# Two streams of sections on five engines: from strict turns to a written order with shorter sections

### What does this kernel compute?

```python
x = _layernorm(x + _L0_attn_ref(x, ...))   # top-96 sparse attention, 8 heads: index scores, top_k, gather, softmax
x = _layernorm(x + _L0_ffn_ref(x, ...))    # 16 experts, 4 chosen per token, and a shared one
x = _layernorm(x + _L1_attn_ref(x, ...))   # selective scan: 256 channels x 16 states along 512 tokens
x = _layernorm(x + _L1_ffn_ref(x, ...))    # 8 experts, 1 chosen per token, with a capacity
```

### What was edited?

A step may now hold marks, `yield PART`, ahead of most waits for another engine; about 80 places in the programs get one. What lies between two yields is a section. `streams` no longer takes turns: each engine has a list in ORDER, whose numbers say how many sections of the first stream to write, then how many of the second, and so on, until both have ended. The instructions that compute, the waits and the buffers are as before; helpers that hold a mark are called with `yield from`. LAG, `idle` and `begun` go. VectorE's list has 322 numbers, for 562 sections of the first stream and 466 of the second; TensorE's has 286, for 539 and 384. `both` stays for the end of an attention beside the keys of the next one.

```diff
-        def idle(steps):
-            for _ in range(steps):
-                yield
+        def phase(steps):
+
+            for part in steps:
+                if part is not PART:
+                    return
+                yield PART
+            yield END
 
         def both(first, second):
 
             while True:
-                ended = [next(g, "end") == "end" for g in (first, second)]
-                if all(ended):
+                ended = 0
+                for steps in (first, second):
+                    for part in phase(steps):
+                        if part is END:
+                            ended += 1
+                        else:
+                            yield PART
+                    yield PART
+                if ended == 2:
                     return
                 yield
 
-        def streams(first_keys, keys, tiles, merges, rest, begun=0):
+        def streams(order, first_keys, keys, tiles, merges, rest):
...
             def first():
-                yield from idle(begun)
                 yield from first_keys
                 yield from attention(0)
...
             def second():
-                yield from idle(LAG)
                 yield from keys(1)
...
-            for _ in both(first(), second()):
-                pass
+            turns = first(), second()
+            for k, sections in enumerate(order):
+                for _ in range(sections):
+                    next(turns[k % 2], END)
...
                     def local_turn(g):
+                        yield PART
                         pe.wait_ge(pl_ok.sem, pl_ok.at(b, 2 * i + g + 1))
...
-                    local_turn(0)
+                    yield from local_turn(0)
                     local_scores(1)
                     yield
...
                     if n >= 2:
+                        yield PART
                         dve.wait_ge(ysum.sem, ysum.at(b, 2 * (n - 1)))
...
-LAG = 7
+PART, END = "part", "end"
+
+ORDER = {
...
+    "gpsimd": (
+        5, 4, 71, 65, 72, 62, 60, 57, 63, 63),
+    "vector": (
+        3, 3, 2, 1, 6, 5, 1, 2, 7, 1, 8, 3, 5, 4, 3, 3, 1, 6, 2, 5, 1, 2, 3, 3, 11, 1, 11, 3, 3, 7, 4, 8, 3,
...
+        2, 2, 1, 1, 1, 3, 1, 1, 2, 1, 2, 3, 8, 1, 3, 1, 1, 2, 1, 1, 1, 56),
+}
```

More of the change, by code:

```diff
@@ L452, in attention @@
                 for _ in range(NT * TILE_PHASES - 1):
-                    next(tile_phases)
+                    yield from phase(tile_phases)
                     yield
@@ L607, in sync_program @@
             sp.dma_start(W[:, later:], w128[:, later:]).then_inc(s_later, 16)
-            streams(keys(0), keys, tiles, merges, rest)
+            streams(ORDER["sync"], keys(0), keys, tiles, merges, rest)
             sp.wait_ge(out_stored.sem, out_stored.at(B - 1, 1))
@@ L766, in tiles @@
                     yield
-                    local_turn(0)
+                    yield from local_turn(0)
                     local_scores(1)
                     yield
-                    local_out(0)
+                    yield from local_out(0)
                     if i >= 1:
-                        merge_turn(b, i - 1)
-                    local_turn(1)
-                    local_rows(0)
+                        yield from merge_turn(b, i - 1)
+                    yield from local_turn(1)
+                    yield from local_rows(0)
                     yield
@@ L801, in tiles @@
                     if i >= 1:
-                        merge_out(b, i - 1)
-                    local_out(1)
+                        yield from merge_out(b, i - 1)
+                    yield from local_out(1)
                     if i < NT - 1:
@@ L806, in tiles @@
                             index_scores(i + 1, h, h)
-                    local_rows(1)
+                    yield from local_rows(1)
                     yield
@@ L811, in tiles @@
                     for c in range(4):
-                        pick(c)
+                        yield from pick(c)
                         if c == 0 and i < NT - 1:
                             for h in range(2, 4):
+                                yield PART
                                 pe.wait_ge(ix_relu.sem, ix_relu.at(b, 4 * i + 3 + h))
@@ L856, in merges @@
                     pe.wait_ge(proj_sb.sem, proj_sb.at(following[b], 3))
-                merge_turn(b, NT - 1)
-                merge_out(b, NT - 1)
+                yield from merge_turn(b, NT - 1)
+                yield from merge_out(b, NT - 1)
                 yield
@@ L976, in top1_out @@
                        start=True, stop=True).then_inc(e_ps.sem, e_ps.up(b))
-                top1_out(0)
-                top1_out(1)
+                yield from top1_out(0)
+                yield from top1_out(1)
+                yield PART
                 pe.wait_ge(mk_ok.sem, mk_ok.at(b, 1))
@@ L1000, in rest @@
                 yield
-                top1_out(2)
+                yield from top1_out(2)
                 yield
                 for u in range(3, 6):
-                    top1_out(u)
+                    yield from top1_out(u)
                 yield
                 for u in range(6, 8):
-                    top1_out(u)
+                    yield from top1_out(u)
                 yield
@@ L1014, in tensor_program @@
             first_keys = keys(0)
-            next(first_keys)
+            for _ in phase(first_keys):
+                pass
             pe.wait_ge(s_load, 48)
@@ L1024, in tensor_program @@
             m.then_inc(s_setp, 1)
-            next(first_keys)
+            for _ in phase(first_keys):
+                pass
             pe.wait_ge(set_v.sem, set_v.at("setup", SET_VEC))
             pe.wait_ge(s_seta, 3)
-            streams(first_keys, keys, tiles, merges, rest, begun=2)
+            streams(ORDER["tensor"], first_keys, keys, tiles, merges, rest)
         def scalar_program(act):
@@ L1075, in tiles @@
                         for h in range(NIH):
-                            index_relu(0, h, h)
+                            yield from index_relu(0, h, h)
+                    yield PART
                     act.wait_ge(q_ps.sem, q_ps.at(b, i + 1))
@@ L1123, in local_keys @@
                         A(own.PLT2[:, :, :].rearrange("p a c -> p (a c)"), own.bank[1][:, :], ACT.Copy).then_inc(pt_sb.sem, pt_sb.up(b))
-                    local_probs(0)
+                    yield from local_probs(0)
                     yield
-                    local_keys(0)
-                    local_probs(1)
+                    yield from local_keys(0)
+                    yield from local_probs(1)
                     yield
@@ L1131, in tiles @@
                     if i >= 1:
+                        yield PART
                         act.wait_ge(oT_ps.sem, oT_ps.at(b, i))
                         A(own.OT[:, :, :].rearrange("p a c -> p (a c)"), own.bank[3][:, 0:256], ACT.Copy).then_inc(oT_sb.sem, oT_sb.up(b))
-                    local_keys(1)
+                    yield from local_keys(1)
                     yield
                     def spread_query():
+                        yield PART
                         act.wait_ge(qt_ok.sem, qt_ok.at(b, i + 1))
@@ L1146, in tiles @@
                     if not spread_by_dve(b, i):
-                        spread_query()
+                        yield from spread_query()
                     if i < NT - 1:
                         for h in range(2):
-                            index_relu(i + 1, h, h)
+                            yield from index_relu(i + 1, h, h)
                     yield
@@ L1156, in tiles @@
                             for h in range(2, 4):
-                                index_relu(i + 1, h, h - 2)
+                                yield from index_relu(i + 1, h, h - 2)
+                        yield PART
                         act.wait_ge(oh_used.sem, oh_used.at(b, round_of(i, c + 1, 0)))
@@ L1297, in rest @@
                         if n >= 2:
+                            if j == 0:
+                                yield PART
                             act.wait_ge(scan_ok.sem, scan_ok.at(b, n - 1))
@@ L1335, in scalar_program @@
             act.preload_act_table_set("natural_log_exp_and_others")
-            next(first_keys)
+            for _ in phase(first_keys):
+                pass
             act.wait_ge(set_v.sem, set_v.at("setup", SET_VEC))
-            streams(first_keys, keys, tiles, merges, rest, begun=2)
+            streams(ORDER["scalar"], first_keys, keys, tiles, merges, rest)
         def gpsimd_program(pool):
@@ L1381, in gpsimd_program @@
             pool.wait_ge(s_seta, 3)
-            streams(keys(0), keys, tiles, merges, rest)
+            streams(ORDER["gpsimd"], keys(0), keys, tiles, merges, rest)
         def vector_program(dve):
@@ L1523, in tiles @@
                         split_table(b)
-                        index_sum(0)
+                        yield from index_sum(0)
                         top8(0, 0)
@@ L1555, in tiles @@
                     if i >= 1:
-                        merge_b(b, i - 1)
```

(35 more changed lines are left out.)

### What did one profiled run look like?

The page is one execution under the profiler, slowest core; times in us unless marked ns, Lnnn a source line. Parts: engine busy times, 40 slices in busy tenths (PEclk is TensorE's granted clock), DMA queues, the critical chain, the costliest instruction groups (busy, mean ns, idle before and its releaser), DMA issues.

```text
span 1395.5 us, 29228 instructions
## 1 busy us (share of the span) xinstructions
PE 893.8 (64%) x11808; PEld 552.5 (40%) x11808; DVE 1001.3 (72%) x2274; ACT 584.5 (42%) x1299; POOL 45.1 (3%) x40
## 2 busy tenths in 40 slices
PE   4765666766767876457666585547657843656665
PEld 2444445555554543324444353424434422212322
DVE  5355565666447674999758476599957659999985
ACT  3543344433434648243232566535215884531200
POOL 0000000000000100000000110000001210000000
PEclk8677878788878887689856798758968976667786
DMA  4111110111012112043010401214203211532300
GB/s 145 31 34 38 41 48 10 36 37 41 11 40 60 43 44 67 20 114 88 10 31 9 100 3 39 64 42 118 66 5 69 62 62 45 153 74 61 91 8 8
DMA packets 85078, 72.20 MB, mean 52 GB/s; under 512 B 24784, under 2 KB 63696, under 8 KB 84752
## 3 DMA queue, kind: packets, MB, share of 16 engines
q1 hardware_dynamic: 84944, 70.34, 19.4%
HBM read 66.51 MB, written 3.80 MB: 50 GB/s over the span
## 4 chain that ended last, share of the span: by engine, by line
DVE 23%; PE 11%; issue 7%; ACT 7%; DMA 2%; SPq 1%; DVEq 0%; POOL 0%; ACTq 0%; POOLq 0%
DVE SG L1806 5%; DVE Y L1893 2%; DVE XP L1813 2%; DVE CV L1813 2%; PE bank L616 2%; DVE big L1797 1%; SPq L553 1%; PE bank L900 1%; PE bank L794 1%; DVE big L1784 1%; PE bank L975 1%; PE bank L949 1%; DVE stats L1651 1%; PE bank L890 1%; ACT SG L1214 1%
## 5 line engine op out<-in xcount | busy, mean ns | idle before, releaser
L794 PE MATMUL bank<-onehot,tparts 128*32 128x256 bf16 x3840 | 152.0, 325 | 90.3 <-DVE onehot L1590 90.3
L794 PEld LDWEIGHTS bank<-onehot,tparts 128*32 128x32 bf16 x3840 | 121.7, 114 | 132.4 <-issue 120.2
L1299 ACT ACTIVATE big<-DEL,Aneg 128x512 f32<-128x512 f32 x128 | 84.9, 713 | 170.9 <-DVE SG L1806 141.0
L1806 DVE TENSOR_TENSOR_SCAN SG<-big 128x512 f32<-128x512 f32 x128 | 149.3, 1208 | 1.5
L949 PE MATMUL bank<-XP,CO 128*128 128x512 f32 x128 | 89.4, 836 | 50.6 <-DVE XP L1813 50.5
L949 PE MATMUL bank<-CV,CO 128*128 128x512 f32 x128 | 81.4, 770 | 45.7 <-DVE CV L1813 45.7
L1543 DVE TENSOR_REDUCE ml<-bank 128x2 f32<-128x384 f32 (+1 forms) x64 | 33.8, 569 | 101.8 <-PE bank L730 58.8
L1161 ACT ACTIVATE GT<-bank 128x256 f32<-128x256 f32 x64 | 24.6, 384 | 159.6 <-PE bank L794 159.4
L828 PE MATMUL bank<-GT,QBD 128*32 128x32 f32 x3072 | 60.2, 214 | 45.7 <-DVE G L1600 33.6
L1590 DVE TENSOR_SCALAR onehot<-ib,CO 128x1024 bf16<-128x1024 f16 x160 | 74.4, 507 | 17.1 <-PE bank L794 15.6
L1106 ACT ACTIVATE relu_s<-bank,nml 128x192 f32<-128x192 f32 (+1 forms) x128 | 53.0, 426 | 69.7 <-DVE nml L1548 69.7
(11 more groups left out here) (288 smaller groups left out, 1840.8 us busy)
## 6 DMA issues: line engine op xcount, KB each, us to landing
BC<-bc_rows SPq DMA_DIRECT2D x128, 256.0 KB, 4.3
ib<-idx_rows SPq DMA_DIRECT2D x64, 256.0 KB, 4.2
rows_bounce<-RO SPq DMA_DIRECT2D x256, 8.5 KB
big<-comb_rows SPq DMA_DIRECT2D x16, 256.0 KB, 5.1
big<-comb_rows SPq DMA_DIRECT2D x8, 512.0 KB, 8.0
W<-w SPq DMA_DIRECT2D x1, 2818.0 KB, 15.3
RB<-rows_bounce SPq DMA_DIRECT2D x16, 136.0 KB, 2.2
X<-x SPq DMA_DIRECT2D x4, 256.0 KB, 2.9
```

The source lines that it names most:

```text
L794: m = mm(own.bank[3 - c % 2][32 * bb:32 * bb + 32, 256 * kind:256 * kind + 256], own.tparts[:, kt, part, 32 * kind:32 * kind + 32], onehot ...
L1299: A(own.dA[:, n % 2, j, :], own.DEL[:, j, :], ACT.Exp, scale=Aneg[:, j, n:n + 1]).then_inc(dA_ok.sem, dA_ok.up(b))
L1806: m = dve.tensor_tensor_scan(own.hs[:, j, :], own.dA[:, n % 2, j, :], own.dBu[:, n % 2, j, :], 0.0, ALU.mult, ALU.add)
```

### How long did it take before?

| | before |
|---|---|
| time, median of 3 (lowest to highest) | 1397.21 us (1394.69 to 1399.96) |
| the profiled execution: time, span | 1397.32 us, 1395.5 us |
| VectorE (DVE) busy | 1001.3 us (72%) |
| TensorE (PE) busy | 893.8 us (64%) |
| ScalarE (ACT) busy | 584.5 us (42%) |
| GpSimd (POOL) busy | 45.1 us (3%) |
| mean granted TensorE clock | 0.783 |

### What was expected?

The prediction took the attentions to be bound by chains between engines, with no engine full. Its terms were 1397 - 125 (idle time filled) + 12 (lonely tail) = 1284, given as 1285 us, range 1215 to 1365 us.

### Faster or slower?

Change in run time: -4.7%.

The changed kernel took 1331.61 us, the median of four runs (1328.13 to 1335.46), against 1397.2 us for the kernel before; the ratio is 0.9531 with a 95% interval of 0.9495 to 0.9566. The forecast was 1285 us: the direction was right, the gain is 66 us in place of 112. The profiled execution is the fastest of the four, 1328.13 us.

A forecast was written before the change was run, and what follows sets the result against it.

The forecast's parts named there:

- waits inside attention steps held VectorE: Two attentions side by side: VectorE busy 63.39 of 100 us; local maximum waited 58.8 and 42.8 us for score matmuls.
- VectorE fills only where two scans overlap: Overlapping scans of both streams: only there is VectorE full, busy 98.46 of 100 us.
- about 40% of the middle's 320 us of idle time: VectorE between set-up and tail: fine interleaving fills about 40% of some 320 us idle, 125 us.
- the first 100 us: Kernel start, mostly set-up: some 48 of VectorE's 395 us idle lie there and mostly stay.
- VectorE's work as unchanged: Whole kernel: no computing instruction added or removed, VectorE's work 1001 us of 1396; only idle time can shrink.
- a lonely tail: Last 56 second-stream sections on VectorE: 35 to 40 us idling against about 25 before, giving some 12 us back.
- The forecast's rival: Woven order stalls at late inputs: middle idles 32 us more, tail takes 12, about 1440 us; slower by over 0.5%: 0.10.

### Why was the prediction right, and where it missed?

The main cause of the measured gain is the division of the steps: at a wait inside a step an engine now does work of the other stream. The clearest comparison is behind the end of attention 0, where whole steps were run in the pace of VectorE's written list, in which the first stream gets ahead. Putting the written sections back there took the kernel from 1485.9 to 1396.4 us where strict turns of whole steps stood ahead of that point, and from 1434.6 to 1331.6 us, the change, where the written sections did (0.066 and 0.069 of the time before).

Division pays at the even pace too. Whole steps in strict turns took 1397 us. Sections took 1302.6 us, a ratio of 0.930, when they were chosen by a rule: an engine takes the stream whose next section has its inputs first, and where both have, the one that is behind a lag of seven steps. In these 95 us lies an earlier start of the second stream, which by itself gave whole steps some 10 us.

Precedence of the first stream costs. With the same rule, but the first stream taken until it is 24 steps ahead, the kernel took 1362.9 us (0.972). The change divides the steps and also lets the first stream ahead. How much of its 29 us over the even pace is due to the lead is not shown, as its lists differ from the rule's in more than the lead.

TensorE's clock can have given part of the gain, but hardly the most of it: in the profiled executions its granted mean rose from 0.783 to 0.801 with the change, and the sections at the even pace were 29 us faster still at 0.792.

| kernel | time, us | ratio | rest 0 begins | from there to the end |
|---|---|---|---|---|
| before: whole steps, even turns | 1397.2 | 1 | 424.2 | 971 |
| the change: sections, first stream precedes | 1331.6 | 0.953 | 384.4 | 942 |
| whole steps: strict turns to attention 0's end, then first stream ahead | 1485.9 | 1.061 | 463.4 | 1026 |
| written sections to attention 0's end, then whole steps, first ahead | 1434.6 | 1.022 | 397.4 | 1040 |
| strict turns to attention 0's end, then written sections | 1396.4 | 0.995 | not taken | not taken |
| whole steps, even turns, second stream begins earlier | 1390.2 | 0.993 | 400.4 | 987 |
| sections, even pace | 1302.6 | 0.930 | 361.5 | 939 |
| sections by the same rule, first stream ahead | 1362.9 | 0.972 | 420.7 | 940 |

Rest 0 is the first work of the second stream behind attention 1, and begins with VectorE's norm statistics. The last column is the span of the profiled execution less the one before it.

- **The forecast said that waits inside attention steps held VectorE while the other stream's section stood behind them.** Right. The local maximum's two waits fell from 101.6 to 37.1 us. VectorE's idle time ahead of attention 1's end fell from 183 to 129 us, and that is 54 of the 79 us that went.
- **The forecast said that VectorE fills only where two scans overlap.** That was misread. Beside attention 3 the scan of rest 1 alone, 26 scans, fills it too, for 96.44 of 100 us in the kernel before:

```profile
900.00:1000.00 100.00, 60.45 (x910) 35.80 (x911) 96.44 (x137) 35.30 (x75) 0.00 (x0) 0.76 0.30 76
```

- **The forecast said that about 40% of the middle's 320 us of idle time, 125 us, would be filled.** This term was mis-sized, and it is the step that failed: 76 us were filled. The rows of the first 100 us and of the last 96, first of the kernel before, then of the kernel after:

```profile
0.00:100.00 100.00, 56.53 (x651) 38.28 (x652) 52.28 (x189) 41.53 (x110) 1.43 (x6) 0.78 0.23 73
...
1300.00:1396.00 96.00, 58.92 (x156) 27.46 (x156) 75.72 (x188) 12.07 (x24) 0.00 (x0) 0.73 0.11 30
```

```profile
0.00:100.00 100.00, 64.81 (x814) 43.74 (x814) 55.45 (x198) 49.29 (x128) 1.43 (x6) 0.80 0.26 74
...
1230.00:1326.00 96.00, 53.64 (x119) 20.98 (x118) 75.81 (x134) 15.15 (x27) 0.00 (x0) 0.73 0.20 52
```

VectorE's idle time in all fell from 395 to 316 us: from 48 to 45 in the first 100 us, from 327 to 251 in the middle, and not at all in the last 96 us, 20 us in both. The 40% rested on no row. Even the sections at the even pace took only 91 us out of the whole idle time (395 to 304).

Nor did I put a price on the first stream's lead. The second stream sets the end, with attention 1 and three rests in a row. The rule with the lead of 24 steps shows the price against the same rule at the even pace: rest 0 began 59 us later, at 420.7 us. By then VectorE had done 20 us more work (260.1 against 239.7 us), which is the first stream's, as the second stood at the same place, and had idled 40 us more (161 against 121 us). Its row up to there:

```profile
0.00:421.00 421.00, 280.84 (x5944) 204.89 (x5944) 260.13 (x793) 181.06 (x497) 1.43 (x6) 0.78 0.17 44
```

In the three kernels divided throughout, the rests behind attention 1 took 939 to 942 us, so that a delay of attention 1 went straight into the time. In the change VectorE was 15.6 us of work ahead of the even pace where rest 0 began (255.3 against 239.7 us), and yet it was busy for as long behind it (755 against 757 us): meetings with GpSimd, told in the last section, added as much again.

- **The forecast took VectorE's work as unchanged, as no instruction that computes is added.** It grew by 9 us, from 1001 to 1010. With the terms above that gives 3 and 76 us less and 9 more, the 70 us between the two spans.
- **The forecast gave 12 us back in a lonely tail, at 7.7 us for a lone scan step with 4.8 us of work.** The tail came, 96 us of it, and cost nothing: the last 96 us hold 20 us of idle time before and after. The rows that I read as a lone scan step hold top-1 sums of the other stream between the scans.

VectorE's timeline of the kernel before shows it (start, us, line, operation, tiles, count):

```profile
1329.84 2.34 DVE L1806 TENSOR_TENSOR_SCAN SG<-big 128x512 f32<-128x512 f32 x2
1332.10 1.20 DVE L1797 TENSOR_TENSOR big<-DU,BC 128x1024 f32<-128x1024 f32 x1
1333.22 1.22 DVE L1813 TENSOR_TENSOR CV<-SG,BC 128x1024 f32<-128x1024 f32 x1
1334.47 3.06 DVE L1893 SCALAR_TENSOR_TENSOR Y<-bank,gate,Y 128x128 f32<-128x128 f32 x8
1337.56 2.34 DVE L1806 TENSOR_TENSOR_SCAN SG<-big 128x512 f32<-128x512 f32 x2
```

And the really lone steps of the changed kernel:

```profile
1246.66 2.34 DVE L1877 TENSOR_TENSOR_SCAN SG<-big 128x512 f32<-128x512 f32 x2
1248.91 1.20 DVE L1868 TENSOR_TENSOR big<-DU,BC 128x1024 f32<-128x1024 f32 x1
1250.03 1.22 DVE L1885 TENSOR_TENSOR XP<-SG,BC 128x1024 f32<-128x1024 f32 x1
1251.28 2.34 DVE L1877 TENSOR_TENSOR_SCAN SG<-big 128x512 f32<-128x512 f32 x2
```

A lone step takes 4.62 us, and VectorE's rows show no wait in it.

- **The forecast's rival had engines standing at late sections of a tightly woven order, at about 1440 us.** It did not come: the written order lost no stage as a whole by more than 14 us (rest 0, 327 to 341 us). A trace of it is the wait for the picked keys from ScalarE, which grew from 15.1 to 40.9 us.

What stays open: why whole steps lose as much as 85 us when the first stream runs ahead. That a stream's next step then stands right behind its last one, with nothing between to cover its waits, fits the rows, but was not tried. Open too is why VectorE idled 40 us more under the rule with the lead, and why the change, whose first stream is ahead as well, began rest 0 36 us before that rule did. Nor were whole steps tried in the attention pair at the change's pace, so that the price of precedence there is known for divided steps alone.

### What carries over to other kernels?

Where two streams share in-order engines, cut their steps at the waits, so that an engine meets the other stream's section there. Then see which stream ends last and give the other no precedence: here one number in the rule was worth 60 us, all of it ahead of the end of the second stream's attention. Precedence for the stream that ends last was not tried. Before calling a stretch of a timeline lonely, look at what stands between its rows.

### What was not expected of the hardware?

Where a product on GpSimd met a scan on VectorE, or a read-out (the 128x1024 product behind two scans), one stood behind the other. In the kernel before, and in the one with sections at an even pace, no scan took over 1.23 us. In the change, where the first stream is ahead, rest 2's experts, whose products are GpSimd's, run beside rest 1's scans (from 945 to 990 us), and rest 3's beside rest 2's (from 1076 to 1122 us). VectorE's scans of the kernel before and of the kernel after (shortest/median/longest ns):

```profile
L1806 DVE TENSOR_TENSOR_SCAN SG<-big x128: 1179/1200/1227, 579.3 to 1346.4; 128x512 f32<-128x512 f32 x128
```

```profile
L1877 DVE TENSOR_TENSOR_SCAN SG<-big x128: 1192/1218/2233, 556.5 to 1280.2; 128x512 f32<-128x512 f32 x128
```

One such meeting in the kernel after, from GpSimd's and VectorE's timelines:

```profile
945.13 2.14 POOL L1433 TENSOR_TENSOR U<-U,big 128x512 f32<-128x512 f32 x1 [123.59 <-DVE U L1802]
...
944.92 1.21 DVE L1885 TENSOR_TENSOR CV<-SG,BC 128x1024 f32<-128x1024 f32 x1
946.16 3.30 DVE L1877 TENSOR_TENSOR_SCAN SG<-big 128x512 f32<-128x512 f32 x2
```

GpSimd's product, 1.27 us at the median before, stands from 945.13 us and ends 1.14 us after VectorE's own operation has ended at 946.13; the first of the two scans then ends about 1 us late. Nine scans and six read-outs took 2.2 to 2.3 us in the kernel after, 15.6 us more together than at 1.21 us each, and VectorE's work at the even pace is 996.2 us against 1010.1. So these meetings are a part of what the change's order costs; how much of the 15.6 us reaches the time was not tried. The Trainium skill, in "SBUF — State Buffer", section "Who interferes with whom", says that only the port pair shared by VectorE and GpSimd contends, and that it is an exclusive lock; the trace agrees with the lock, since the product ends 1.14 us after VectorE's operation and the scan about 1 us late: the two stand one behind the other.
